# Rounding the expert weights on the vector engine instead of GpSimd, beside a recurrence of 512 steps

### Which function is being tuned?

```python
def cell(h, x):                                   # 512 times, each from the last h
    gi = x @ W_ih + b_ih;  gh = h @ W_hh + b_hh
    r = sigmoid(i_r + h_r);  z = sigmoid(i_z + h_z);  n = tanh(i_n + r * h_n)
    h_new = (1.0 - z) * n + z * h

def ternary_quant(w):                             # W_up, W_gate, W_down: 2048 x 512 each
    scale = mean(abs(w)) + 1e-8
    return clip(round(w / scale), -1.0, 1.0) * scale

x = x + attention(gru(cond, x))
x = x + ffn(mixing(x))                            # up, gate, down with the ternary weights
```

### What does the change do?

The 48 pieces are rounded by the vector engine in 96 halves of 128x256. Call `j` of `ternary` finishes half `j - 1` (is it above the upper limit, minus the mark of below) and begins half `j` (the mark of below, in f16), so it spans 97 steps: the first 97 after the limits are known in which the table gives the vector engine nothing else. GpSimd waits for each finished piece, stores it and loads the piece after next. There are two output buffers instead of one, and the buffer that only absorbs the magnitude pass lends its memory. The magnitude pass begins at step 2 instead of 20.

```diff
-    ABS_STEP = 20
+    ABS_STEP = 2
+    def vector_has_work(t):
+        if any(name in ("copy_o", "normalise", "row_max", "rotate", "add_attention", "sum_blocks")
+               for name, _ in parts_at.get(t, ())):
+            return True
+        head, k = divmod(t - FOLD_STEP, FOLD_PACE)
+        if 0 <= head < NH and k != 1:
+            return True
+        i, k = divmod(t - MIX_STEP, MIX_PACE)
+        if 0 <= i < 2 * C and k == 0:
+            return True
+        return latent_at(t)[1] in (3, 5, 8, 9, 11, 12)
+
+    TERN_AT = [t for t in range(LIMIT_STEP + 2, T) if not vector_has_work(t)][:2 * NPIECE + 1]
+    tern_at = {t: j for j, t in enumerate(TERN_AT)}
+    def pieces_before(t):
+        return sum(TERN_AT[2 * i + 2] < t for i in range(NPIECE))
...
+            def ternary(j):                              # vector engine
+                if j > 0:
+                    i, half = divmod(j - 1, 2)
+                    at = slice(half * HALF_TW, half * HALF_TW + HALF_TW)
+                    w = i // (NPIECE // 3)
+                    if half == 0 and i >= 2:
+                        dve.wait_ge(tern_stored, 16 * (i - 1))
+                    dve.wait_ge(below_done, j)
+                    dve.scalar_tensor_tensor(tern_piece[i % 2][:, at], raw[:, i % 2, at], limits[:, 0, w:w + 1],
+                                             below[(j - 1) % 2], ALU.is_gt, ALU.subtract).then_inc(tern_done, 1)
+                if j < 2 * NPIECE:
+                    i, half = divmod(j, 2)
+                    at = slice(half * HALF_TW, half * HALF_TW + HALF_TW)
+                    w = i // (NPIECE // 3)
+                    if j == 0:
+                        dve.wait_ge(limit_step, LIMITS_SET)
+                    if j >= 2:
+                        dve.wait_ge(tern_done, j - 1)
+                    if half == 0:
+                        dve.wait_ge(ld_raw[i % 2], (NPIECE + i) // 2 * 16 + 16)
+                    dve.tensor_scalar(below[j % 2], raw[:, i % 2, at], limits[:, 1, w:w + 1], None, ALU.is_lt
+                                      ).then_inc(below_done, 1)
...
+                if t in tern_at:
+                    ternary(tern_at[t])
...
-            def ternary(i):                              # GpSimd
-                w, n = divmod(i, NPIECE // 3)
-                k = NPIECE + i
-                pool.wait_ge(ld_raw[k % 2], k // 2 * 16 + 16)
-                pool.tensor_scalar(below[:], raw[:, k % 2], limits[:, 1, w:w + 1], None, ALU.is_lt
-                                   ).then_inc(below_done, 1)
-                pool.tensor_scalar(raw[:, k % 2], raw[:, k % 2], limits[:, 0, w:w + 1], None, ALU.is_gt
-                                   ).then_inc(below_done, 1)
-                pool.wait_ge(below_done, 2 * i + 2)
-                if i > 0:
-                    pool.wait_ge(tern_stored, i * 16)
-                pool.tensor_tensor(tern_piece[:], raw[:, k % 2], below[:], ALU.subtract).then_inc(tern_done, 1)
-                pool.wait_ge(tern_done, i + 1)
-                pool.dma_start(tern_scratch[w, :, n * TW:n * TW + TW], tern_piece[:]
-                               ).then_inc(tern_stored, 16)
+            def store_ternary(i):
+                w, n = divmod(i, NPIECE // 3)
+                pool.wait_ge(tern_done, 2 * i + 2)
+                pool.dma_start(tern_scratch[w, :, n * TW:n * TW + TW], tern_piece[i % 2]).then_inc(tern_stored, 16)
                 if i + 2 < NPIECE:
-                    load_raw(i + 2, k + 2)
+                    load_raw(i + 2, NPIECE + i + 2)
...
             for q in range(len(TILES)):
+                ready = pieces_before(sum(TILES[q]) + 8) if q < len(TILES) - 1 else NPIECE
+                for i in range(stored, ready):
+                    store_ternary(i)
+                stored = ready
                 roots(q)
-                if q < len(TERN_AFTER):
-                    for i in range(TERN_AFTER[q - 1] if q else 0, TERN_AFTER[q]):
-                        ternary(i)
```

More of the change, by code:

```diff
@@ L65 @@
 WARM_MIX = (4, 24, 8, 6)
-TERN_AFTER = (22, 38, NPIECE)
+HALF_TW = TW // 2
 def flat(x):
@@ L198, in recurrence_and_attention @@
     limits = sb("limits", [P, 2, 3])
-    below = sb("below", [P, TW])
-    tern_piece = sb("tern_piece", [P, TW], F16)
+    abs_out = sb("abs_out", [P, TW])
+    below = [abs_out[:, i * HALF_TW // 2:(i + 1) * HALF_TW // 2].bitcast(F16) for i in range(2)]
+    tern_piece = [abs_out[:, TW // 2:].bitcast(F16), sb("tern_piece", [P, TW], F16)[:]]
     kv_t, k_rot = x_t[:, 0], x_t[:, 1]
@@ L216, in rz_full @@
     def rz_full(tile, s):
-        return below[:] if tile == 0 and s == 1 else flat(lat_sq[:])
+        return abs_out[:] if tile == 0 and s == 1 else flat(lat_sq[:])
     rms = sb("rms", [P, 2])
@@ L285, in recurrence_and_attention @@
     LIMIT_STEP = ABS_STEP + 2 * NPIECE + 2
+    LIMITS_SET = 3
     START = {start + width: q for q, (start, width) in enumerate(TILES[:-1])}
@@ L297, in recurrence_and_attention @@
     parts_at = background()
+    def vector_has_work(t):
[10 more added lines that the diff above has]
+    TERN_AT = [t for t in range(LIMIT_STEP + 2, T) if not vector_has_work(t)][:2 * NPIECE + 1]
+    assert len(TERN_AT) == 2 * NPIECE + 1
+    tern_at = {t: j for j, t in enumerate(TERN_AT)}
+    def pieces_before(t):
+        return sum(TERN_AT[2 * i + 2] < t for i in range(NPIECE))
     n_terms = n_bank[:, 0:6 * C].rearrange("p (m s) -> p m s", s=6)
@@ L779, in abs_sums @@
                 act.wait_ge(ld_raw[i % 2], i // 2 * 16 + 16)
-                act.activation(below[:], raw[:, i % 2], ACT.Abs,
+                act.activation(abs_out[:], raw[:, i % 2], ACT.Abs,
                                accum_out=abs_part[:, i // (NPIECE // 3), i % (NPIECE // 3):i % (NPIECE // 3) + 1]
@@ L1245, in _ @@
                 load_raw(i, NPIECE + i)
-            pool.wait_ge(limit_step, 3)
             pool.wait_ge(filled, 2)
+            stored = 0
             for q in range(len(TILES)):
+                ready = pieces_before(sum(TILES[q]) + 8) if q < len(TILES) - 1 else NPIECE
+                for i in range(stored, ready):
+                    store_ternary(i)
+                stored = ready
                 roots(q)
-                if q < len(TERN_AFTER):
-                    for i in range(TERN_AFTER[q - 1] if q else 0, TERN_AFTER[q]):
-                        ternary(i)
             pool.wait_ge(tern_stored, NPIECE * 16)
```

### What did one profiled run look like?

One profiled execution on the slowest core, in us unless ns is written; L12 is line 12 of the kernel. 1 busy time (PEld: TensorE's weight loads), 2 busy tenths in 40 slices (PEclk: granted clock), 3 DMA queues, 4 the chain that ended last, 5 costly groups with the idle time before them and its releaser, 6 DMA issues. The chain is left out here.

```text
span 1705.4 us, 92153 instructions; the slowest of 8 cores (1694.3 to 1705.4 us)
## 1 busy us (share of the span) xinstructions
PE 1617.8 (95%) x40485; PEld 1205.4 (71%) x40485; DVE 1160.2 (68%) x6391; ACT 529.1 (31%) x2659; POOL 301.5 (18%) x303
## 2 busy tenths in 40 slices
PE   5999999999889999999998999999999999999998
PEld 2666687777656786667766778777877787777777
DVE  3666667776787677677677776777677766666443
ACT  3233344442222332123222332233223332333223
POOL 0000001000799305860066000000000000000000
PEclk9999999999988899689989999999999999999999
DMA  9011114430222101210011000000000000000400
GB/s 276 24 34 47 47 47 125 136 118 4 74 86 67 32 4 31 67 58 4 4 41 46 4 4 4 4 4 4 4 4 4 4 4 4 4 3 4 150 1 14
DMA packets 21095, 68.05 MB, mean 40 GB/s; under 512 B 5074, under 2 KB 7890, under 8 KB 20180
## 3 DMA queue, kind: packets, MB, share of 16 engines
q0 software_dynamic: 9984, 31.47, 6.0%
q1 hardware_dynamic: 10708, 30.68, 5.7%
HBM read 55.32 MB, written 6.82 MB: 36 GB/s over the span
## 5 line engine op out<-in xcount | busy, mean ns | idle before, releaser
L440 PEld LDWEIGHTS bank<-h_parts,late 128*128 128x128 f16 x8192 | 434.1, 96 | 121.3 <-issue 121.3
L440 PE MATMUL bank<-h_parts,late 128*128 128x2 f16 x8192 | 479.3, 165 | 0.0
L443 PE MATMUL bank<-h_parts,late 128*128 128x4 f16 x8192 | 472.6, 165 | 0.0
L443 PEld LDWEIGHTS bank<-h_parts,late 128*128 128x128 f16 x8192 | 439.5, 96 | 0.0
L762 ACT ACTIVATE n_coef<-pre 128x4 f32<-128x4 f32 x512 | 106.9, 209 | 985.0 <-DVE pre L957 985.0
L425 PE MATMUL bank<-late,h_parts 128*2 128x256 f16 x8192 | 329.2, 280 | 36.7 <-DVE h_parts L977 28.6
L963 DVE STREAM_TRANSPOSE turn<-bank 128x128 f32<-128x128 f32 x512 | 162.1, 317 | 265.5 <-PE bank L432 261.2
L432 PE MATMUL bank<-late,h_parts 128*2 128x256 f16 x8192 | 330.6, 282 | 8.3 <-DVE h_parts L982 8.0
L425 PEld LDWEIGHTS bank<-late,h_parts 128*2 128x2 f16 x8192 | 169.2, 83 | 111.1 <-DVE h_parts L977 84.6
L432 PEld LDWEIGHTS bank<-late,h_parts 128*2 128x2 f16 x8192 | 196.9, 86 | 56.7 <-DVE h_parts L982 20.1
L977 DVE TENSOR_TENSOR_SCAN h_parts<-h_coef,h_arg 128x32 f16<-128x32 f32 x512 | 125.0, 244 | 142.0 <-ACT h_arg L766 142.0
(11 more groups left out here) (186 smaller groups left out, 2182.8 us busy)
## 6 DMA issues: line engine op xcount, KB each, us to landing
raw<-in_ffn POOLq DMA_DIRECT2D x96, 256.0 KB, 3.1
fold_in<-in_fold SPq DMA_DIRECT2D x16, 576.0 KB, 4.5
tern_scratch<-tern_piece POOLq DMA_DIRECT2D x48, 128.0 KB, 2.1
late<-tern_scratch SPq DMA_DIRECT2D x3, 2048.0 KB, 15.7
wqk_mem<-in_w_hh SPq DMA_DIRECT2D x4, 768.0 KB, 11.8
wvo_mem<-in_w_ih SPq DMA_DIRECT2D x4, 768.0 KB, 15.9
w_rope_in<-in_w_rope SPq DMA_DIRECT2D x8, 192.0 KB, 5.0
x_t<-in_x_t SPq DMA_DIRECT2D x1, 1024.0 KB, 14.2
```

Of the source, the lines that this page charges most:

```text
L440: pe.matmul(n_terms[:, m, 1:5:2], w_low[:, c, RZ + m * P:RZ + m * P + P], h_parts[:, c, 6:7].to_broadcast([P, 2]), start=(m == 0 and c == ...
L443: mm = pe.matmul(n_terms[:, m, 1:5].rearrange("p (i s) -> p i s", i=2), w_high[:, c, RZ + m * P:RZ + m * P + P], h_parts[:, c, 4:6].unsque ...
```

### How long did it take before?

| | |
|---|---|
| time, median of 3 runs | 1706.16 us (1701.21 to 1757.53) |
| span of the profiled execution, slowest core | 1705.4 us (cores 1694.3 to 1705.4) |
| busy: PE, DVE, ACT, POOL | 95%, 68%, 31%, 18% of the span |
| POOL busy from 400 to 960 us | 162.6 us to 700, 106.3 us after it |
| POOL's operations on a piece | 1.58, 1.58 and 1.27 us, then two DMA issues of 0.61 and 0.54 us |
| raw piece, issue to landing | 3.1 us (median of 96) |

### Faster or slower?

Faster: a run takes 4.5% less time than it did.

The changed kernel took 1630.83 us (median), and the ratio to the kernel before is 0.9545, 95% interval 0.9491 to 0.9598: 4.6% faster. Of 1706.16 us that is 1628.5 us. The prediction was 1641 us. Some executions of either kernel show a lower granted clock on the cores of one die and take some per cent longer (1724.01 us here, 1757.53 us before), and the ratio is taken from the others.

What follows compares the result with a forecast made beforehand. The prediction took the kernel to be bound by its recurrence of 512 dependent steps. From 1706 us it took 75 for the removed GpSimd passes and added 10 for the vector engine's new work: 1641 us, range 1620 to 1665.

Steps and rivals of the forecast that it cites:

- the two engines' contention: In the recurrence's steps: GpSimd passes hold up vector operations, making steps 3.6 to 4.0 us instead of 2.7.
- the fallen clock behind it: On TensorE during rounding: granted clock 0.74 to 0.92 instead of 1.00, following the contention; no time of its own given.
- The removed time: Steps beside GpSimd's rounding: removing all 144 passes saves about 80 us, put at 75 us for tile boundaries.
- Three slow stretches: Windows of 16, 16 and 18 steps during GpSimd's rounding: 49 us of excess for 161 us of GpSimd time.
- The added time: Vector engine, 97 steps: one comparison and one combination, 0.6 us together, put at 0.1 us a step, 10 us.
- The forecast's way to end slower: In the recurrence: late raw pieces stall the vector engine 2 us for each of 48, giving 1772 us; slower 0.02.

### Why was the prediction right, and where its terms were off?

**The main cause.** The kernel became 78 us faster because GpSimd's 144 rounding passes, 213 us of work off the chain of the recurrence, had held up the short vector operations that are on it. With these passes left out of the kernel before and every DMA kept, the time fell from 1706 to 1627 us (ratio 0.9535, 0.9506 to 0.9565), as far as with the change (0.9545, 0.9491 to 0.9598). With like passes put back beside the changed kernel, writing to memory that nothing reads, 68 us returned. In the profile the collision is plain: in the kernel before without its comparisons a vector addition of 128x4 elements, 0.14 to 0.17 us otherwise, starts 0.04 us after a GpSimd subtraction of 1.26 us and lasts 1.25 us. The prediction said that the two engines' contention made the steps long, and this held; its other half, the fallen clock behind it, is taken up below.

The Trainium skill says, in "SBUF — State Buffer", § Who interferes with whom, that a vector instruction with two SBUF inputs contends with a GpSimd instruction that reads SBUF and not with one that only writes. The runs agree: with eight GpSimd memsets in place of the three passes, about as busy (290 us), the loop's operations with two SBUF inputs kept their lengths (160.4 us in all for 1024 additions, against 160.5 without memsets), and only 14 us were lost. In the loop only the small tensor_scalar operations were held there, one for 0.58 us beside a memset of 0.57 us; the same section of the Trainium skill names that operation among those that can contend, in its two-port modes. That section of the Trainium skill also says that the pair of ports that the two engines share is given to the one that issues first for its whole instruction, and that the other blocks fully. The subtractions agree (1.25 of 1.26 us), but the comparisons do not: beside passes of 1.6 us no addition of the step lasted over 0.63 us and no tensor_scalar operation over 0.89 us.

**The removed time was put too low: 75 us forecast, 82 us measured.** Three slow stretches gave an excess of 49 us for 161 us of GpSimd time, hence about 80 us for all of the rounding (82 by its own numbers, 49 x 269 / 161). The prediction then took 5 us off because tile boundaries lie in the stretches. That was not needed: in steps 100 to 344, the same steps of the kernel before with and without GpSimd's passes differ by 82.4 us.

**The added time was put too high: 10 us forecast, 0.3 us measured over the 245 steps that hold all the rounding.** The prediction reckoned with a pair of 0.6 us in an idle gap of 0.68 us and added 0.1 us a step for safety. The pair really holds the vector engine for 0.77 us (0.40 and 0.37 from start to start), more than the gap. It fits all the same, because the gap as the profile counts it begins at the end of the operation before, while the next operation can start 0.07 us after that one's start. From there to the next step's transpose are 0.78 us in steps without the pair (median), which the pair fills to the last: steps with it take 2.73 us, as those without. That leaves no margin for larger pieces; none were tried.

**The forecast's way to end slower did not come about.** It was that raw pieces arrive late and the vector engine stands in the loop. In the trace the vector engine waited for a raw piece once, for 0.9 us. Pieces landed in 3.0 us (median), as assumed, and the steps that round are spread widely (97 of the 239 from 104 to 342).

**Two small terms were missing**, both against the change in the profiled execution: 4.4 us in the first 20 steps and 2.1 us behind the last step. In the first five steps the slowest core ran at a granted clock of 0.50 (the lower level, 1.2 GHz); four of them took 3.8 us and one 4.8, where 2.7 to 3.0 is usual. This is put down to the scatter of the cores and not to the change: on that core the first 20 steps took 64.8 us, on the other seven 58.7 to 62.2, and in the kernel before 59.7 to 62.2. The 2.1 us stand in the trace of the kernel without rounding as well (2.0), and their cause is open. The two main terms together were 17 us too pessimistic and these small ones some 6 us too optimistic, so that the time came out about 10 us under the forecast and inside its range of 1620 to 1665 us.

**How much of the 82 us is TensorE's clock.** By place in the step, against the kernel without rounding, the kernel before lost 30.0 us from the first transpose to the scan that makes the new state in full, 27.0 us from there to the end of its low part, and 25.4 us from that to the next transpose, where TensorE works through the recurrent weights. The first two are vector operations held up. Of the third, 23.4 us lie in 33 of the 245 steps, those in which the granted clock was below 1.00 at that place; 21 steps in which a tensor_scalar operation lasted over 0.25 us at full clock cost 1.3 us. In 17 of the 33 such an operation was held too, but the kernel with the subtractions alone shows the clock by itself: no tensor_scalar operation was held, and the 21 steps with a fallen clock hold all of its 15.7 us. So of the 82 us some 57 went with the held operations and some 23 with the clock. The prediction put no number on this split.

Why the clock fell is less sure. Over steps 100 to 344 its mean was 0.927 before, 0.951 with the passes put back, 0.954 with the subtractions alone, 0.985 to 0.993 with comparisons or memsets alone, and 1.00 in the two kernels without such passes. In the main it was lower the more the steps were stretched, which suggests that it follows the stalls; a run that held the clock up during the stalls was not tried.

### What carries over to other kernels?

In a chain of short dependent vector operations, ask of each GpSimd pass not whether it is on the path but which vector operations it meets: those with two SBUF inputs beside a pass that reads, and small tensor_scalar operations beside a comparison or a memset. Here a subtraction with two SBUF inputs cost 0.72 us of run time per microsecond that it ran, a comparison with one 0.17, and a memset, which only writes, 0.07 (14 us for 205 us). Price the remedy by the time from one operation's start to the next one's: bulk work of 0.77 us a step, cut to the engine's wait for TensorE, was free on the very engine that the chain runs through. To find such a case, compare the longest and the median duration of the chain's smallest operations (1.20 against 0.17 us beside the rounding here), since busy shares show nothing of it.

### What did the runs show of the hardware beyond what was expected?

Which of the loop's operations was held depended on what GpSimd did:

- Subtractions of 1.26 us (two SBUF inputs) held additions of 128x4 for their whole length, and the scans and the subtraction with two SBUF inputs up to 1.33 us, but no tensor_scalar operation: 17 of these ran beside a subtraction alone in the kernel before, and none took over 0.17 us. With the subtractions alone, 61 us of them cost 44 us.
- Comparisons of 1.6 us (one SBUF input, limits as a scalar operand) held both kinds, but not for their whole length: additions to 0.63 us, a scan and a 128x4 tensor_scalar to 0.89 us. With the comparisons alone, 154 us of them cost 26 us.
- Memsets (writes alone) held the tensor_scalar operations alone, to 0.60 us: 205 us of them cost 14 us.

The scan of the loop that takes one of its two inputs from PSUM lasted 0.21 us at most in every one of these kernels. DMA traffic had no part in it: at 141 GB/s a step took 2.78 us, at 4 GB/s 2.73 us.
